# Mixture-of-experts stages: norms by batch inside the attention, places counted on TensorE, rows gathered expert by expert

## The diff under test

The norms of an expert stage become filler steps of the attention ahead: as soon as a batch has been added to x, its norm steps are queued there. Router matmuls are done batch by batch. The counts over tiles are accumulated by bf16 matmuls in PSUM. The normed rows are stored to DRAM as they are (four plain DMAs); for every slot the number of its row is found by a product of two one-hot matrices, and GpSimd gathers each expert's rows from DRAM, five indirect DMAs per expert, straight into the tile that the experts read. The zero fill of the slots is gone.

```diff
 class Prologue: (sync)
-        for k in ("x0", "x3"):
-            for j in range(E * SLOTS // 1024):
-                e.dma_start(K.slots[k][1024 * j:1024 * j + 1024, :].rearrange("(t p) d -> p t d", p=128),
-                            view(K.zeros, "p (t d) -> p t d", d=D)).then_inc(K.s["zero"], 16)
 class CrossAttention: (vector)
-                    self.fill(3)
+                    self.fill(6 if self.norms else 3)
...
                 e.tensor_tensor(X, X, view(K.ps[:, 7, 0:256], "p (a c) -> p a c", a=2), ALU.add).then_inc(s("added"), 1)
+                if self.norms and w % 2 == 0:
+                    self.extra = chain(self.extra, self.norms(e, w // 2 - 1, s.at("added", w)))
...
+        self.fill(999)
         if self.last:
             self.last(e)
 class Experts: (vector)
-        self.v_norm(e)
-        for b in range(B):
-            self.v_columns(e, b)
-        e.wait_ge(*s.at("routed", 1))
+        e.wait_ge(*s.at("routed", B))
 (v_places)
-        v(e.tensor_copy(fl(pre), ps[:, 0, 0:n]))
-        v(e.tensor_copy(fl(a), ps[:, 1, 0:n]))
-        src, dst = a, c
-        for d in (1, 2, 4, 8):
-            e.wait_ge(v.sem, v.n)
-            v(e.tensor_tensor(dst[:, :, d:, :], src[:, :, d:, :], src[:, :, :NT - d, :], ALU.add))
-            v(e.tensor_copy(dst[:, :, :d, :], src[:, :, :d, :]))
-            src, dst = dst, src
...
+            t = v(e.tensor_tensor(pre[:, k], view(ps[:, 0, at:at + NT * E], "p (t e) -> p t e", t=NT), oh[:, k], ALU.mult))
+        t = v(e.tensor_reduce(rank, pre, AX.X, ALU.add))
...
+        self.v_rows_of_places(e)
...
+    def v_rows_of_places(self, e):
+        K, s, ps = self.K, self.s, self.K.ps
+        low, col = view(self.low, "p k t -> p (k t)"), view(self.col, "p k t -> p (k t)")
+        columns, slots = bc(K.columns, 1, 2 * NT), lambda n: bc(K.idx, 1, n)
+        e.wait_ge(*s.at("parts", 1))
+        e.tensor_tensor(self.col_hot, columns, bc(col, 2, 5 * E), ALU.is_equal).then_inc(s("col_hot"), 1)
+        for z in (slice(0, 9), slice(9, 18), slice(18, 2 * NT)):
+            e.tensor_tensor(self.low_hot[:, z], slots(z.stop - z.start), bc(low[:, z], 2, 128), ALU.is_equal).then_inc(s("low_hot"), 1)
+            if z.start == 0:
+                e.wait_ge(*s.at("col_hot", 1))
+                tiles = bc(bc(K.idx[:, 0:NT], 1, 2), 3, 5 * E)
+                e.tensor_tensor(view(self.col_ids[:, :, 1], "p (k t) c -> p k t c", k=2),
+                                view(self.col_hot, "p (k t) c -> p k t c", k=2), tiles, ALU.mult).then_inc(s("col_tiles"), 1)
+        e.wait_ge(*s.at("index", 1))
+        K.v(e.tensor_copy(self.fetch, ps[:, 1, 0:5 * E]))
+        e.wait_ge(K.v.sem, K.v.n)
+        e.scalar_tensor_tensor(self.fetch.bitcast(I32), ps[:, 1, 5 * E:10 * E], 128.0, self.fetch, ALU.mult, ALU.add
+                               ).then_inc(s("indexed"), 1)
 (tensor)
         for b in range(B):
-            if b >= 2:
-                e.wait_ge(*s.at("cols", b - 1))
-            e.wait_ge(*self.normed(b))
+            e.wait_ge(*s.at("ready_rows", 4 * b + 4))
             K.turn_rows(e, K.XN, b, 6 + b % 2).then_inc(s("rows_turned"), 1)
-        e.wait_ge(*s.at("cols", B))
-        for i in range(NT):
-            last = e.matmul(ps[:, 2, E * i:E * i + E], K.tokens(i), self.router, start=True, stop=True, ...)
-        last.then_inc(s("routed"), 1)
...
+            e.wait_ge(*s.at("cols", b + 1))
+            for i in range(4 * b, 4 * b + 4):
+                last = e.matmul(ps[:, 2, E * i:E * i + E], K.tokens(i), self.router, start=True, stop=True, ...)
+            last.then_inc(s("routed"), 1)
+        e.wait_ge(*s.at("one_hot", 1))
+        self.pe_count(e)
+        e.wait_ge(*s.at("col_rows", 1))
+        e.wait_ge(*s.at("col_tiles", 1))
+        for i in range(2 * NT):
+            if i in (0, 9, 18):
+                e.wait_ge(*s.at("low_hot", i // 9 + 1))
+            last = e.matmul(ps[:, 1, 0:10 * E], self.low_hot[:, i], view(self.col_ids[:, i], "p w c -> p (w c)"),
+                            start=i == 0, stop=i == 2 * NT - 1, skip_group_check=True)
+        last.then_inc(s("index"), 1)
...
+    def pe_count(self, e):
+        K, s, n = self.K, self.s, NT * E
+        if self.k_major:
+            hot = view(self.oh, "p k t e -> p k (t e)")
+            to = view(K.ps[:, 0, 0:2 * n], "p (k c) -> p k c", k=2)
+        else:
+            hot, to = view(self.both, "p (k t) e -> p k (t e)", k=1), view(K.ps[:, 0, 0:n], "p (k c) -> p k c", k=1)
+        last = e.matmul(to, K.lowerb, hot, start=True, stop=False, skip_group_check=True)
+        for t in range(1, NT):
+            last = e.matmul(to[:, :, E * t:n], K.ones3, hot[:, :, 0:n - E * t], start=False, stop=t == NT - 1,
+                            skip_group_check=True)
+        if self.k_major:
+            for t in range(NT):
+                last = e.matmul(view(to[:, 1], "p (t e) -> p t e", t=NT), K.ones3, bc(self.oh[:, 0, t, :], 1, NT), ...)
+        last.then_inc(s("counted"), 1)
...
 (pe_in)
-        e.wait_ge(*s.at(f"xe{x}", 16))
+        e.wait_ge(*s.at(f"xe{x}", 80))
...
 (scalar)
+        e.wait_ge(*s.at("col_hot", 1))
+        e.activation(self.col_ids[:, :, 0], self.col_hot, ACT.Copy, scale=self.K.row).then_inc(s("col_rows"), 1)
 (gpsimd)
-        for i in range(NT):
-            for k in range(2):
-                e.indirect_dma_start(xs, bass.IndirectOffsetOnAxis(put[:, k, i:i + 1], 0), K.XN[:, i, :], None,
-                                     bounds_check=E * SLOTS - 1, oob_is_err=False).then_inc(s("put"), 16)
...
+        e.wait_ge(*s.at("rows_stored", 16 * B))
+        e.wait_ge(*s.at("indexed", 1))
+        for x in range(E):
+            for j in range(5):
+                m = min(128, self.cap - 128 * j)
+                e.indirect_dma_start(self.xe[0:m, x, j, :], None, xs,
+                                     bass.IndirectOffsetOnAxis(fetch[0:m, 5 * x + j:5 * x + j + 1], 0),
+                                     bounds_check=B * S - 1, oob_is_err=False).then_inc(s(f"xe{x}"), 16)
 (sync)
-        e.wait_ge(*s.at("put", 512))
-        for x in range(E):
-            e.dma_start(self.xe[:, x], xs[SLOTS * x:SLOTS * x + SLOTS, :].rearrange("(t p) d -> p t d", p=128)
-                        ).then_inc(s(f"xe{x}"), 16)
+        for b in range(B):
+            e.wait_ge(*s.at("ready_rows", 4 * b + 4))
+            e.dma_start(xs[S * b:S * b + S, :].rearrange("(t p) d -> p t d", p=128), K.XN[:, 4 * b:4 * b + 4, :]
+                        ).then_inc(s("rows_stored"), 16)
 class SwigluExperts: (norm_steps; GeluExperts has one norm)
+        yield from K.norm_steps(e, K.X, K.XN, b, s("first_norm"), ready)
+        yield from K.norm_steps(e, K.XN, K.XN, b, s("ready_rows"), s.at("first_norm", 4 * b + 4))
```

More of the change, by code:

```diff
@@ L130, in __init__ @@
         self.lenB = words(B)
-        self.idx = words(L)
+        self.idx = words(128)
+        self.row = words(1)
+        self.columns = words(5 * E)
+        self.lowerb = words(64).bitcast(BF16)
         self.sel3 = words(3)
@@ L155, in __init__ @@
         self.late = self.base + 12288 + 14000
-        self.zeros = m.mem[:, self.late - 1024:self.late]
     def xweights(self, n):
@@ L284, in __init__ @@
         self.delta = Delta(K, "delta", K.late)
-        self.ends = [(K.s["first_cleared"], 3), (K.s["tau_scaled"], 1)]
+        self.ends = [(K.s["first_cleared"], 2), (K.s["tau_scaled"], 1)]
     def sync(self, e):
@@ L308, in sync @@
         e.dma_start(K.iota8, d["idx"][0:E].partition_broadcast(128)).then_inc(later, 16)
-        for k in ("x0", "x3"):
-            for j in range(E * SLOTS // 1024):
-                e.dma_start(K.slots[k][1024 * j:1024 * j + 1024, :].rearrange("(t p) d -> p t d", p=128),
-                            view(K.zeros, "p (t d) -> p t d", d=D)).then_inc(K.s["zero"], 16)
+        e.dma_start(K.row, d["row"]).then_inc(later, 16)
         W12, W3 = moe0_weights(K)
@@ L328, in gpsimd @@
         e.memset(K.xT[:, :, 0:32], 0.0).then_inc(K.s["first_cleared"], 1)
-        e.memset(K.zeros, 0.0).then_inc(K.s["first_cleared"], 1)
     def vector(self, e):
@@ L396, in __init__ @@
         self.K, self.n, self.before, self.arrive, self.last, self.early = K, n, before, arrive, last, early
+        self.norms = None
         self.w = K.xw[n]
@@ L756 @@
 class Experts:
-    TOTALS = dict(rows=NT, rows_turned=B, cols=B, routed=1, lessened=1, exped=1, one_hot=2, counted=1, placed=1, fetchable=1,
-                  put=512, xe0=16, xe1=16, xe2=16, xe3=16, xe4=16, xe5=16, xe6=16, xe7=16, xe_turned=2 * E, xe_cols=2 * E,
+    TOTALS = dict(ready_rows=NT, rows_stored=16 * B, rows_turned=B, cols=B, routed=B, lessened=1, exped=1, one_hot=1, counted=1,
+                  parts=1, col_hot=1, col_rows=1, col_tiles=1, low_hot=3, index=1, indexed=1, fetchable=1,
+                  xe0=80, xe1=80, xe2=80, xe3=80, xe4=80, xe5=80, xe6=80, xe7=80, xe_turned=2 * E, xe_cols=2 * E,
```

(140 more changed lines are left out.)

## What the kernel has to compute

```
x = x + cross_attention_0(layernorm(x), ctx)
x = x + experts_0(layernorm(x))          # first expert stage
...                                      # attention 1, conv, window attention, 6-layer transformer, attention 3
x = x + experts_3(layernorm(x))          # second expert stage

experts(h):                              # 2048 tokens, 8 experts, top 2
    h = layernorm(h) * g + b             # experts_0 only
    probs = softmax(h @ Wr.T)
    weight, expert = top_2(probs)
    rank = number of earlier assignments to the same expert
    keep those with rank < cap           # cap = 640 (experts_0), 538 (experts_3)
    y[expert, rank] = ffn_expert(h[token])       # hidden size 512; SwiGLU or GELU
    return sum over the two choices of weight * y[expert, rank]
```

## Where the time went without the edit

| | us |
|---|---|
| median of 3 runs | 2875.2 |
| lowest, highest | 2866.82, 2877.59 |
| profiled execution, own time | 2871.44 |
| its span in the profile | 2869.6 |

### Profiler output for the unedited kernel

The page is one execution under the profiler, slowest core; times in us unless marked ns, Lnnn a source line. Parts: engine busy times, 40 slices in busy tenths (PEclk is TensorE's granted clock), DMA queues, the critical chain, the costliest instruction groups (busy, mean ns, idle before and its releaser), DMA issues. The chain is left out here.

```text
span 2869.6 us, 83614 instructions
## 1 busy us (share of the span) xinstructions
PE 2268.1 (79%) x36376; PEld 1561.0 (54%) x36376; DVE 1962.0 (68%) x4359; ACT 1265.5 (44%) x2309; POOL 1080.3 (38%) x834
## 2 busy tenths in 40 slices
PE   6924938545698989898999999999999898689172
PEld 3523824333366666666666666666666666545162
DVE  4451225575899798978898889898889898454311
ACT  2402304342365556555555555555555555234030
POOL 0013050000465555555455545554555555200314
PEclk9956958866899999999999999999999999889586
DMA  7002010000011021112111211121111111200022
GB/s 250 37 7 60 24 39 2 1 0 2 26 32 34 26 58 33 34 32 58 32 35 32 58 32 36 32 58 32 36 32 29 31 36 32 77 31 1 18 66 58
DMA packets 71859, 110.86 MB, mean 39 GB/s; under 512 B 11394, under 2 KB 56712, under 8 KB 64966
## 3 DMA queue, kind: packets, MB, share of 16 engines
q1 hardware_dynamic: 67398, 97.88, 12.3%
q0 software_dynamic: 4096, 7.63, 0.9%
HBM read 42.29 MB, written 16.78 MB: 21 GB/s over the span
## 5 line engine op out<-in xcount | busy, mean ns | idle before, releaser
L2567 POOL TENSOR_TENSOR mem<-mem 128x512 f32<-128x512 f32 x384 | 517.5, 1359 | 370.7 <-DVE mem L2134 370.7
L1859 PE MATMUL ps<-mem 128*128 128x512 f32 x768 | 399.7, 620 | 5.0 <-DVE mem L2134 1.3
L2388 ACT ACTIVATE mem<-ps 128x512 f32<-128x512 f32 x384 | 227.7, 599 | 216.0 <-PE ps L1859 162.6
L2574 POOL TENSOR_TENSOR mem<-mem 128x1024 f32<-128x1024 f32 x96 | 182.1, 1897 | 323.5 <-DVE mem L2176 323.5
L2129 DVE TENSOR_TENSOR mem<-ps,mem 128x512 f32<-128x512 f32 x384 | 257.8, 671 | 56.8 <-ACT mem L2388 56.8
L2409 ACT ACTIVATE mem<-ps 128x512 f32<-128x512 f32 x384 | 217.2, 605 | 114.3 <-PE ps L1880 112.9
L2134 DVE TENSOR_TENSOR mem<-ps,mem 128x512 f32<-128x512 f32 x384 | 260.8, 679 | 0.0
L1941 PEld LDWEIGHTS ps<-mem 64*64 64x64 f32 x12288 | 195.5, 136 | 101.2 <-issue 99.4
L2141 DVE TENSOR_REDUCE mem<-mem 128x16 f32<-128x1024 f32 x192 | 231.7, 1207 | 0.0
L1941 PE MATMUL ps<-mem 64*64 64x32 f32 x12288 | 207.0, 221 | 27.2 <-issue 18.3
L2580 POOL TENSOR_TENSOR mem<-mem 128x1024 f32<-128x1024 f32 x96 | 182.3, 1899 | 117.8 <-DVE mem L2203 117.2
(11 more groups left out here) (281 smaller groups left out, 4255.0 us busy)
## 6 DMA issues: line engine op xcount, KB each, us to landing
mem<-mem SPq DMA_DIRECT2D x48, 768.0 KB, 5.9
mem<-in_Wqkv SPq DMA_DIRECT2D x6, 1536.0 KB, 7.4
mem<-mem SPq DMA_DIRECT2D x36, 256.0 KB, 3.5
x<-mem SPq DMA_DIRECT2D x10, 512.0 KB, 6.6
mem<-x SPq DMA_DIRECT2D x16, 320.0 KB, 5.7
y<-mem SPq DMA_DIRECT2D x16, 320.0 KB, 2.5
mem<-in_W12T SPq DMA_DIRECT2D x8, 512.0 KB, 7.1
mem<-in_L3W SPq DMA_DIRECT2D x16, 256.0 KB, 5.5
```

The lines of the kernel that those rows point to most:

```text
L1859: e.matmul(self.K.ps[:, o, :], self.columns(u, bb), self.K.l2[l % 2]["Wqkv"][:, 512 * i:512 * i + 512], start=True, stop=True, skip_group_ ...
L2388: e.activation(self.SQ[:, 512 * j:512 * j + 512], self.K.ps[:, self.ROTATE[i], :], ACT.Square).then_inc(s("squared"), 1)
L2567: e.tensor_tensor(t1[:, cols], t1[:, cols], self.T2[:, cols], ALU.add).then_inc(s("rotated"), 1)
```

## Forecast, written ahead of the run

It took the unoverlapped chain from attention through norms, router, places and scatters to experts to set the end. Gathers 72, added work -13, norms and router 18, longer attentions -8 make 69 us saved: 2806 us, range 2788 to 2826.

## Measured

Run time went down by 2.3%.

The changed kernel takes 2807.41 us (median of 4 runs, 2800.91 to 2811.94) against 2873.87 us before: ratio 0.9771, 95% interval 0.9750 to 0.9792. The profiled execution took 2811.94 us, its span is 2810.1 us. Timed again in another session, the same kernel took 2813.88 us (5 runs, 2807.23 to 2825.12), ratio 0.9801 (0.9776 to 0.9827).

What follows compares the result with a forecast made beforehand.

Steps and rivals of the forecast that it cites:

- 36 per stage: Ahead of each stage's first expert: five gathers, 9 us with landing, replace 45 us with 32 scatters; 36 us saved per stage.
- later gathers hide behind the experts: During the experts: the gathers after the first five, 6.5 us per expert, hide behind an expert's compute.
- The step for added work: One-hot products, TensorE's tail and index arithmetic, less the dropped prefix sums: 6 us lost per stage, 7 in the second.
- 7.2 said: One-hot products in small DVE steps: 6,656 elements make about 7.2 us.
- said to take 15.5 us: After attention's work on DVE: router and columns alternate between TensorE and ACT, 4 x 3.9 = 15.5 us.
- the saving of 10 and 8 us: Norms moved into attention, only the last batch's left at its end, router counted in: 10 and 8 us saved.
- filled norms lengthen the attentions by 4 each: In the attention ahead of each expert stage: norms run as filler lengthen it by 4 us each.
- another way it could go: Strongest rival: slow gathers and norms stretching attention undo the gain, about 2877 us; outcome chances same 0.02, slower 0.02.
- gathers that pace the experts: Rival's first part: at 2.6 us each, 13 us per expert exceeds the second stage's 9; with later first expert, 47 back.
- norms that stretch the attentions by 15 us each: Rival's second part: norms moved into the attentions lengthen each by 15 us, giving back the rest of the gain.

## Looking back

### Why the prediction was right, and the step of it that failed

The forecast was 2806 us, 69 less than before. 2807.4 was measured, and 2813.9 when the same kernel was timed again; the range of 2788 to 2826 holds both.

The main cause is the number of indirect DMAs ahead of the first expert. GpSimd issues one every 1.30 us. Before, 32 scatters and then a load stood between the indices and the first transposes, 46.2 and 46.1 us in the two stages; now five gathers do, 10.8 and 10.2 us. That is 71 us saved, where the forecast said 36 per stage. With the first expert alone made to wait for all 40 gathers, TensorE waited 56.9 us instead of 11.1 in the first stage and 54.7 instead of 10.4 in the second, and the kernel took 2904.9 us (one run), 97.5 more than the changed one and 30.5 more than the kernel before. That kernel still had the shorter path, one DMA into the tile in place of a scatter and a load, and wrote no zeros; so the gain is in the order, and not in these. The attention's first addition, too, starts at 60.63 us, 60.67 before: the zeros had held nothing up until then. The last of the five gathers starts at 219.94 us and TensorE at 224.26, 4.3 us for issue, landing and semaphore. By the Trainium skill (DMA: Bandwidth & Descriptors, "Anatomy of one DMA — SWDGE (gpsimd) path") such a DMA has a fixed part of about 2.0 us; the 80 gathers of rows took somewhat more, 2.6 us in the median from issue to landing, and the fifth, on which the first expert waits, about twice that part.

That later gathers hide behind the experts was right too. The first stage's experts took 118.6 us, 119.5 before. The second's took 83.4 instead of 80.8, of which the gathers beneath account for 0.9: with all gathers done beforehand it was 82.5. What the other 1.7 us are is not shown.

The step for added work, 6 and 7 us, measured 4.4 and 7.1. The one-hot tables and their product took 7.6 us of DVE, for 7.2 said (a straight proportion from the 0.42 us that a step of 256 elements took before would have said 10.9). The router by batch, said to take 15.5 us from the end of the attention's work on DVE, took 15.2 from TensorE's first transposes (178.78 us) to the logits (193.98). And the saving of 10 and 8 us between the attention's last addition and the logits measured 11.7 and 8.7.

The step that failed is "filled norms lengthen the attentions by 4 each". The first attention grew by 16.3 us between its first and last addition (12.4 and 17.9 in two other traces that have it as changed), the second by nothing (1.3 shorter). In the first there are two norms per batch, about 9.4 us of dependent DVE steps of 0.2 us, and DVE works in program order. Three things were overlooked. The attention's own norms for its last batch queue behind the experts' norms of the first, and a fill empties the queue before DVE goes on; from 98 to 106 us TensorE has 2 us of work,

```profile
98.00:106.00 8.00, 2.06 (x10) 1.29 (x10) 5.40 (x29) 0.60 (x1) 1.09 (x1) 0.50 0.11 33
```

where before, over the same 8 us, it had more than twice that:

```profile
98.00:106.00 8.00, 5.37 (x44) 2.44 (x33) 4.53 (x9) 2.19 (x4) 1.09 (x1) 0.74 0.01 3
```

(Busy us and instructions of TensorE's matmuls, its weight loads, DVE, ScalarE and GpSimd, then TensorE's granted clock.) The third and fourth additions are 23.8 us apart instead of 18.1. The second batch's norms do the same on a smaller scale: from 134 to 138 us DVE is busy 3.51 us, and TensorE 1.82 where it had 3.52. TensorE's clock falls behind it, and the sixth and seventh additions are 13.9 us apart instead of 9.7 (the last section has the rows). And the third batch's norms are not done when they could be, but only later, ahead of the last addition. DVE idles 10.45 us with these norms queued, and then does them while TensorE's result lies ready:

```profile
150.33 1.76 DVE L663 RECIPROCAL mem<-ps 128x256 f32<-128x256 f32 x1 [10.45 <-PE ps L550]
...
166.56 1.11 DVE L253 TENSOR_SCALAR mem<-mem 128x128 f32<-128x128 f32 x4
167.59 0.41 DVE L601 TENSOR_TENSOR mem<-mem,ps 128x256 f32<-128x256 f32 x1
```

The last two additions are 14.2 us apart instead of 7.2. With these norms done right behind the sixth addition, they were 7.2 us apart, the idle time before the reciprocal was 0.21 us, and from the sixth addition to the last it took 20.5 us instead of 28.1.

So in the first stage the move of the norms and the router by batch did not save the 6 us of the forecast (10 less 4); they lost some. From the attention's first addition to the logits it is 133.4, 129.5 and 134.9 us in the three traces that have this stage as changed, and 128.7 before. In the three that have its norms at its start, and the router by batch all the same, it is 125.6, 126.2 and 126.2 us: the move of the norms alone lost about 6.6 us. In the second stage it is 102.8 us as changed and 112.8 before, 10 us saved where 4 were forecast (8 less 4); without the move of the norms it is 110.9, so 8 of them are the move's.

That the forecast came out so close owes to luck. By stage it had 36 and 33 us less; the profiled pair has 27.2 and 36.2. The first stage's miss, about 10 us on the stretch just told, is in part made good by the second's, 6 us the other way. The sum is 69 and the profiled pair shows 59.5, the medians 66.5. The forecast also named another way it could go, with two parts: gathers that pace the experts, and norms that stretch the attentions by 15 us each, about 2877 us together (its terms add up to 2875). The first part did not come. The second came in the first attention, in its full size, and not in the second.

One thing stays open, the first stage's norms. That the second stage's belong in the attention shows in the kernel's time: with the first stage's norms put back it took 2808.1 us and with both put back 2818.3, in one session and with no run of the one among those of the other. What the move loses in the first stage does not show there. Against 2808.1 us with that stage's norms put back, and 2805.6 with the third batch's norms at once, the changed kernel itself took 2807.4 us in one session and 2813.9 in another; with both of these remedies, one in each stage, it took 2809.7 beside the 2813.9. Code that is the same in all of them, from the first stage's gathers of outputs to the second attention's first addition, takes 2197.3 us before and between 2200.0 and 2203.4 us in the others, a spread half as large as what was to be told apart. That the first stage's norms should not be in the attention as they are is thus shown by stage times only.

### What to carry to other kernels

Where an engine issues many small indirect DMAs ahead of a consumer that takes them in groups, order them by consumer: count only those ahead of the first group, and check that the rest come faster than they are consumed (here 6.5 us of gathers per expert, for eight experts in 83.4 us). Work moved as filler into another stage is not free when the engine works in order: ask at each forced emptying of the queue which result of the host stage stands behind it, and whether the queue was served in the waits before. In a kernel with a long middle, judge a change of a few us by the stretch it acts on, and by medians of one session alone: 10 us showed there, 4 did not.

### What the runs showed of the hardware

Where DVE's norm steps kept TensorE waiting, TensorE's granted clock fell, and it was low when the work came. From 98 to 106 us it was 0.50, that is 1.2 GHz, where it had been 0.74 before. A second low stretch follows in the middle of the attention. These are the four us ahead of it and the ten us in it, in the changed kernel:

```profile
134.00:138.00 4.00, 1.82 (x30) 1.18 (x24) 3.51 (x11) 2.40 (x4) 0.00 (x0) 1.00 0.03 8
140.00:150.00 10.00, 9.53 (x96) 4.29 (x86) 0.00 (x0) 2.51 (x5) 0.00 (x0) 0.55 0.00 0
```

The same before:

```profile
134.00:138.00 4.00, 3.52 (x57) 2.03 (x60) 0.85 (x2) 1.17 (x3) 0.00 (x0) 1.00 0.02 4
140.00:150.00 10.00, 7.71 (x116) 4.30 (x108) 4.78 (x5) 3.89 (x7) 0.00 (x0) 0.98 0.01 2
```

It is no accident of one execution: from 134 to 148 us the granted clock is 0.67, 0.70, 0.63 and 0.63 in the four traces with the first stage's expert norms in this attention, and 1.00 in the four without. At 0.55 TensorE was busy 9.53 of 10 us, and DVE waited 10.45 us for its result, 6.08 before. That this longer wait is in part the slow clock is inferred from these numbers; no run changes the clock alone. The Trainium skill (TensorE: Matmul & The Clock Gate, "What's actually happening") has the engine in two states, 1.2 GHz when it was idle and 2.4 GHz when it was busy; the windows agree, 0.50 in all the stretches between attention and experts (168 to 224 us) and 0.96 beneath the experts.

Also, one and the same kernel gave medians of 2807.4 and 2813.9 us in two sessions, and single runs from 2800.9 to 2825.1 us.
